# Chunked causal linear attention: a second state tile between the two chunks of a group

**Profile.** The page is one execution under the profiler, slowest core; times in us unless marked ns, Lnnn a source line. Parts: engine busy times, 40 slices in busy tenths (PEclk is TensorE's granted clock), DMA queues, the critical chain, the costliest instruction groups (busy, mean ns, idle before and its releaser), DMA issues.

```text
span 870.7 us, 18750 instructions
## 1 busy us (share of the span) xinstructions
PE 774.2 (89%) x5542; PEld 711.2 (82%) x5543; DVE 623.7 (72%) x1825; ACT 427.6 (49%) x875; POOL 310.1 (36%) x272
## 2 busy tenths in 40 slices
PE   4889998989898989670899999999997999999993
PEld 2657887878787878560899999899996999999983
DVE  6779898989898987773565765786557755566674
ACT  0535645464646463700556456545554555546560
POOL 1230226262626262345222332353225322223434
PEclk8889999999999999985899999999999899999997
DMA  8500203030303032136222443344325332222534
GB/s 271 163 24 2 74 1 122 0 122 0 122 0 122 0 123 75 50 129 203 79 45 43 89 93 57 75 127 91 55 41 143 99 49 49 46 40 47 136 84 110
DMA packets 52110, 69.64 MB, mean 80 GB/s; under 512 B 7536, under 2 KB 44400, under 8 KB 52080
## 3 DMA queue, kind: packets, MB, share of 16 engines
q0 software_dynamic: 18336, 35.93, 17.7%
q1 hardware_dynamic: 33168, 32.81, 12.4%
q10 hardware_dynamic: 576, 0.54, 0.2%
HBM read 44.78 MB, written 25.53 MB: 81 GB/s over the span
## 4 chain that ended last, share of the span: by engine, by line
PE 57%; issue 14%; DVE 13%; POOL 5%; DMA 4%; ACT 2%; DVEq 1%; SPq 1%; ACTq 0%; POOLq 0%
PE ff L438 5%; PE ff L440 5%; PE ff L439 5%; PE at L769 4%; PE at L768 4%; PE at L767 4%; PE at L438 4%; PE at L440 4%; PE at L439 4%; PE yp L767 3%; PE yp L768 3%; PE yp L769 3%; POOL slots L1674 2%; DMA slots<-h,pos_u 2%; DVE stats L1044 2%
## 5 line engine op out<-in xcount | busy, mean ns | idle before, releaser
L1767 POOL DMA_INDIRECT out<-xn,tok_u x70 | 120.5, 1722 | 245.0 <-DVE xn L1564 239.0
L1543 DVE TENSOR_TENSOR act_lo<-r_ring,act_hi 128x256 fp32r<-128x256 f32 (+1 forms) x256 | 117.5, 473 | 83.6 <-ACT act_hi L974 81.4
L438 PE MATMUL ff<-xt_hi,up_hi 128*128 128x256 f32 (+3 forms) x432 | 145.1, 336 | 15.2 <-ACT act_hi L974 5.7
L973 ACT ACTIVATE r_ring<-ff,b_cur 128x256 f32<-128x256 f32 (+1 forms) x140 | 73.7, 527 | 145.4 <-PE ff L440 144.1
L440 PE MATMUL ff<-xt_hi,up_lo 128*128 128x256 f32 (+3 forms) x432 | 139.2, 322 | 0.0
L439 PE MATMUL ff<-xt_lo,up_hi 128*128 128x256 f32 (+3 forms) x432 | 139.0, 322 | 0.0
L438 PEld LDWEIGHTS ff<-xt_hi,up_hi 128*128 128x128 f32 x432 | 82.5, 191 | 31.0 <-issue 13.0
L440 PEld LDWEIGHTS ff<-xt_hi,up_lo 128*128 128x128 f32 x432 | 82.5, 191 | 5.6
L768 PE MATMUL at<-down_lo,act_hi 128*128 128x256 f32 x304 | 86.0, 283 | 0.0
L767 PE MATMUL at<-down_hi,act_hi 128*128 128x256 f32 x304 | 86.0, 283 | 0.0
L769 PE MATMUL at<-down_hi,act_lo 128*128 128x256 f32 x304 | 86.0, 283 | 0.0
(11 more groups left out here) (293 smaller groups left out, 2235.4 us busy)
## 6 DMA issues: line engine op xcount, KB each, us to landing
hob<-slots SPq DMA_DIRECT2D x72, 132.0 KB
raw_down<-in_w POOLq DMA_DIRECT2D x9, 1024.0 KB, 6.5
raw_up<-in_w POOLq DMA_DIRECT2D x9, 1024.0 KB
xa<-in_x SPq DMA_DIRECT2D x18, 256.0 KB, 4.7
out<-x SPq DMA_DIRECT2D x16, 256.0 KB
xr<-in_x SPq DMA_DIRECT2D x14, 256.0 KB, 3.9
slots<-pad_rows SPq DMA_DIRECT2D x8, 264.0 KB, 4.7
out<-xn,tok_u POOLq DMA_INDIRECT x70
```

The source lines that it names most:

```text
L438: pe.matmul(dst, lh, rh, start=(k == 0), stop=False)
L973: act.activation(r_ring[:, m, 0:P * width], src, ACT.Relu, bias=b1_cur[:, m:m + 1])
L1543: V.tensor_tensor(r_lo[:, m, 0:P * width], r_ring[:, m, 0:P * width], r_hi[:, m, 0:P * width].bitcast(F32), ALU.subtract).then_inc(s["r_sp ...
L1767: G_.indirect_dma_start(out.rearrange("b n d -> (b n) d"), bass.IndirectOffsetOnAxis(ap=tok_u[:, t:t + 1], axis=0), y[:, t, :], None, boun ...
```

**Old kernel.**

- median of three runs: 872.46 us (871.77 to 875.89)
- profiled execution, its own time: 872.34 us
- span of the trace: 870.7 us
- TensorE matmul busy in the span: 774.2 us (89%)
- VectorE busy in the span: 623.7 us (72%)
- TensorE busy, 196 to 242 us: 43.11 of 46.00 us
- VectorE busy, 196 to 242 us: 40.68 of 46.00 us
- GpSimd busy, 196 to 242 us: 20.54 of 46.00 us
- granted TensorE clock, 196 to 242 us: 1.00

**Computes.**

```python
def step(carry, qkv):
    KV, Ks = carry
    q, k, v = qkv
    KV = KV + k[:, :, None] * v[:, None, :]
    Ks = Ks + k
    num = jnp.einsum('bf,bfd->bd', q, KV)
    den = jnp.sum(q * Ks, axis=-1, keepdims=True) + eps
    return ((KV, Ks), num / den)
...
x = x + attn_out
h = _layer_norm(x, ln2_w, ln2_b)
x = x + _linear(gelu(_linear(h, f1_w, f1_b)), f2_w, f2_b)
...
# then: modulate, choose 2 of 8 experts per token, run the experts, add the gated sum
```

**Modification.** A second tile, `middle`, holds the state after the first chunk of a group. The sum of keys times values of the first chunk is made ahead of the routing product, VectorE adds it to `state` to make `middle`, and the second chunk's queries are multiplied with `middle` in place of `state`. The cross block of the scores, its mask and its product with the values go. The second chunk's sum is made where the whole sum was made before, and is added to `middle` to make the next `state`. TensorE waits for the copied t3 tiles ahead of the first half of the carry, a wait that the routing product has anyway.

```diff
-        causal = sb("causal", [P, 3 * P])
+        causal = sb("causal", [P, 2 * P])
...
+        middle = sb("middle", [P, DV])
...
             def scores(a):
                 for b in range(B):
                     pe.wait_ge(s["v_ready"], a * B + b + 1)
-                    pe.matmul(AT[1 + b][:, 0:GB], keys[FEATS[b], 0:P], queries[b][FEATS[b], 0:GB], start=True, stop=True)
+                    pe.matmul(AT[1 + b][:, 0:P], keys[FEATS[b], 0:P], queries[b][FEATS[b], 0:P], start=True, stop=True)
                 for b in range(B):
-                    pe.matmul(AT[1 + b][:, GB:GB + P], keys[FEATS[b], P:GB], queries[b][FEATS[b], P:GB],
+                    pe.matmul(AT[1 + b][:, P:GB], keys[FEATS[b], P:GB], queries[b][FEATS[b], P:GB],
                               start=True, stop=True).then_inc(s["s_done"], 1)
...
             def attend(a):
-                pe.wait_ge(s["kt_copied"], a + 1)
                 for b, t, dst in ATTENDED:
                     pe.wait_ge(s["masked"], a * B + b + 1)
-                    pe.matmul(dst[:, 0:DV], probs[:, b, P * t:P * t + P], val[:, TT * b, :], start=True, stop=False)
-                    if t:
-                        pe.matmul(dst[:, 0:DV], probs[:, b, 2 * P:3 * P], val[:, TT * b + 1, :], start=False, stop=False)
+                    pe.matmul(dst[:, 0:DV], probs[:, b, P * t:P * t + P], val[:, TT * b + t, :], start=True, stop=False)
                 pe.wait_ge(s["state_ready"], a)
+                pe.wait_ge(s["middle_ready"], a + 1)
                 for b, t, dst in ATTENDED:
-                    pe.matmul(dst[:, 0:DV], queries[b][FEATS[b], P * t:P * t + P], state[FEATS[b], :],
+                    before = middle if t else state
+                    pe.matmul(dst[:, 0:DV], queries[b][FEATS[b], P * t:P * t + P], before[FEATS[b], :],
                               start=False, stop=True).then_inc(s["av_done"], 1)
 
-            def carry(a):
-                for t in range(TT):
-                    for b in range(B):
-                        last = pe.matmul(carry_bank[FEATS[b], 0:DV], kt[:, t, FEATS[b]], val[:, TT * b + t, :],
-                                         start=(t == 0), stop=(t == TT - 1))
+            def carry(a, t):
+                if t == 0:
+                    pe.wait_ge(s["kt_copied"], a + 1)
+                for b in range(B):
+                    last = pe.matmul(carry_bank[FEATS[b], :], kt[:, t, FEATS[b]], val[:, TT * b + t, :],
+                                     start=True, stop=True)
                 last.then_inc(s["kv_done"], 1)
...
                 if F:
                     ffn_up(i - 1, range(6, 7))
+                if A:
+                    if G:
+
+                        pe.wait_ge(s["t3_copied"], (i - 1) * KD)
+                    carry(i, 0)
                 if G:
                     route(i - 2)
...
                 if A:
-                    carry(i)
+                    carry(i, 1)
...
-                    V.tensor_tensor(probs[:, b, :], AT[1 + b][:, 0:3 * P], causal[:], ALU.mult).then_inc(s["masked"], 1)
+                    V.tensor_tensor(probs[:, b, :], AT[1 + b][:, 0:GB], causal[:], ALU.mult).then_inc(s["masked"], 1)
...
+            def middle_state(a):
+                dve.wait_ge(s["kv_done"], a * TT + 1)
+                dve.wait_ge(s["state_ready"], a)
+                V.tensor_tensor(middle[:], state[:], carry_bank, ALU.add).then_inc(s["middle_ready"], 1)
+
             def carry_state(a):
-                dve.wait_ge(s["kv_done"], a + 1)
-                V.tensor_tensor(state[:], state[:], carry_bank[:, 0:DV], ALU.add).then_inc(s["state_ready"], 1)
+                dve.wait_ge(s["kv_done"], a * TT + TT)
+                dve.wait_ge(s["middle_ready"], a + 1)
+                V.tensor_tensor(state[:], middle[:], carry_bank, ALU.add).then_inc(s["state_ready"], 1)
...
                 if NEXT and not first:
                     centre_x()
+                if A:
+                    middle_state(i)
                 if G:
                     best_two(i - 2)
```

More of the change, by code:

```diff
@@ L134, in adaln_moe_program @@
         h3t = raw_up[:, 0, :].rearrange("p (k n) -> p k n", k=KD)
-        probs = raw_up[:, 1, 0:2 * 384].rearrange("p (b n) -> p b n", b=B)
+        probs = raw_up[:, 1, 0:2 * GB].rearrange("p (b n) -> p b n", b=B)
         elu = sb_marked("elu", [P, GW])
@@ L223, in adaln_moe_program @@
         down_bank = [FF[0], FF[1], AT[0], YP]
-        carry_bank = TP[1]
+        carry_bank = TP[1][:, 0:DV]
         ATTENDED = ((0, 0, AT[0]), (1, 0, AT[2]), (0, 1, AT[1]), (1, 1, TP[0]))
@@ L242, in adaln_moe_program @@
                 t1_lo t2_lo h_ready hob_ready xn1_ready elu_min qk_ready
-                v_ready act_split gap_ready picked_ready pos_ready weights_ready masked h2_ready state_ready xn2_ready
+                v_ready act_split gap_ready picked_ready pos_ready weights_ready masked h2_ready state_ready xn2_ready middle_ready
                 ff2_read x2_ready h3_ready res_ready phase1_over xr_last rstd_a_ready rstd_b_ready
@@ L380, in _ @@
             sp.wait_ge(s["av_done"], NG * NT)
-            sp.wait_ge(s["kv_done"], NG)
+            sp.wait_ge(s["kv_done"], NG * TT)
             sp.dma_start(first_down[:], w2[0].rearrange("(m p) n -> p m n", p=P)).then_inc(s["ld_first"], 16)
@@ L893, in iteration @@
                     act.wait_ge(s["kt_done"], i + 1)
-                    act.wait_ge(s["kv_done"], i)
+                    act.wait_ge(s["kv_done"], i * TT)
                     act.activation(kt[:, 0:TT, :], AT[0][:, 0:GB].rearrange("p (t n) -> p t n", t=TT), ACT.Copy) \
@@ L1229, in values_out @@
             def values_out(a):
-                dve.wait_ge(s["kv_done"], a)
+                dve.wait_ge(s["kv_done"], a * TT)
                 for b in range(B):
@@ L1624, in _ @@
                                   pattern=[[-1, P]], channel_multiplier=1))
-            for o in (0, 2):
+            for o in range(TT):
                 step(G_.affine_select(out=causal[:, P * o:P * o + P], in_=causal[:, P * o:P * o + P],
```

**After the run.** About level: a run takes 0.31% less time than it did.

The change takes 871.12 us (median of 20 runs, 869.05 to 872.91) against 873.13 us for the kernel before (20 runs, 871.05 to 877.31). The ratio is 0.9969, 95% interval 0.9956 to 0.9982: 2.7 us less, 1.6 to 3.8 (the two medians lie 2.0 us apart; where this text gives a kernel's gain or loss in us beside a ratio, it is worked out from the ratio). The profiled execution took 871.24 us, its span is 869.6 us. TensorE is busy 764.2 us (774.2 before), VectorE 624.6 us (623.7 before).

The account below looks back on a forecast made before the run. The prediction took a loop through VectorE, GpSimd and a DMA to bound groups from the third on. With 1.2 us from six groups and some from the first two, together about 2.5 us, it forecast 870.0 us, range 866.0 to 873.5.

Parts of the forecast that it names:

- The loop through VectorE, GpSimd and the scatter binds, TensorE works in its shadow: Groups from the third on: VectorE's h3 waits for the scatter, issued behind VectorE's last statistics; 61.6 us in seven waits.
- TensorE's full saving: If TensorE were the limit: 1.07 us a group, 8.6 us over eight groups, giving 863.9 us; chance of faster 0.27.
- A steady group wins 0.2 us on VectorE, 1.2 us in six: VectorE's work inside the loop, groups from the third on: about 0.2 us less a group, 1.2 us for six.
- -0.25 + 0.42 - 0.34: VectorE per group, in us: two shorter masks, the added middle-state operation, and the denominators' wait that should go.
- The wait of 0.34 us at the denominators: VectorE's wait for the last attention products should go, 0.34 us, as those products end about half a microsecond earlier.
- In the first two groups no scatter binds, and some of the 1.07 us each should show: First two groups: part of TensorE's saving of 1.07 us a group should shorten them.
- the four value products: On TensorE, standing between, so the middle state should be ready before TensorE asks for it.
- The rival that would have made it slower: Early half carry delays the routing product 0.5 us; each group loses 0.67 us, 5.4 in all, 877.9 us; chance slower 0.08.

Follow-up runs that it names:

- +640: The change with a spare of 96 bytes put ahead of act_hi, against the kernel before: 872.98 us, ratio 0.9997 (0.9980 to 1.0014).

**Why the prediction was right in its number and wrong in its reasons.**

**The main cause.** The gain, 2.7 us by the ratio of 0.9969, does not come from the smaller attention. It comes from the expert phase, whose code is the same: it fell from 482.4 to 480.1 us in the profiled pair. Its 1,680 second-layer products follow one another more closely, one form of them every 118.3 ns in place of 120.0, all forms together every 116.8 in place of 118.3, which makes 2.5 us. They do so because the change moved their stationary tiles in memory by 544 bytes. With the old computation and only the addresses of the change, the ratio was 0.9981 (0.9962 to 0.9999) and the expert phase 480.2 us; with the change and every old tile at its old address, the ratio was 1.0025 (1.0005 to 1.0045) and the expert phase 482.7 us. With nothing but 32 bytes put ahead of these tiles, the ratio of the old kernel was 0.9975 (0.9953 to 0.9998). No step of the prediction had the addresses in it.

**"The loop through VectorE, GpSimd and the scatter binds, TensorE works in its shadow": right, as far as the runs show.** In the first phase, up to VectorE's last write of h3, TensorE's busy time fell by 8.9 us (343.3 to 334.4), and the phase became 1.2 us longer. Saved time came back as a wait for VectorE's `act_lo` ahead of and inside the second layer, 0.7 us before and 6.6 us after. With the cross block left out and nothing put in its place, 7.4 us less of TensorE's work bought 5.0 us (3.2 to 6.8); one addition of 0.42 us a group on VectorE, for which nothing waits, left 1.3 us of that (-0.7 to 3.4). TensorE's full saving, which would have given 863.9 us, did not come.

**"A steady group wins 0.2 us on VectorE, 1.2 us in six": this sum failed.** (Its terms, -0.25 + 0.42 - 0.34, make 0.17 us, 1.0 in six.) The work was sized well: a mask went from 551 to 416 ns (forecast 0.13 us less), and the added state took 0.41 us (forecast 0.42). The wait of 0.34 us at the denominators, which was to go in every group, was read from a group ahead of which the granted clock had fallen to 0.50. In groups 3 to 6 of nine profiled executions, those without such a fall have no such wait with the old attention, and VectorE's stretch from the masks to the state update takes 16.75 to 16.85 us before and 16.83 to 16.86 after: nothing is won. In groups behind such a fall the wait does go, but a wait for the routing product takes its place, and the mean is 17.43 us before and 17.35 after.

**"In the first two groups no scatter binds, and some of the 1.07 us each should show": this step failed.** Those groups became 2.0 us longer (67.43 to 69.46 us). The prediction took it that the four value products would cover the making of the middle state, and had only a steady group's rows. In the first groups VectorE is late with it, and TensorE has nothing else to do. TensorE's timeline after, in group 0 and group 1:

```profile
42.99 0.60 PE L618 MATMUL tp<-val,raw_up 128*128 128x258 f32 x2
48.38 0.45 PE L623 MATMUL at<-state,qk 64*128 64x258 f32 x1 [4.80 <-DVE middle L1336]
...
79.37 0.60 PE L618 MATMUL tp<-val,raw_up 128*128 128x258 f32 x2
81.11 0.45 PE L623 MATMUL at<-state,qk 64*128 64x258 f32 x1 [1.14 <-DVE middle L1336]
```

In group 0 VectorE first prepares the rows of the next group, and makes the middle state at 47.82 us, after that work. Counted from the group's mask, the products with the state start 7.29 us later in all five executions of the change, and 5.1 to 6.1 us later with the old attention, although the change has fewer value products ahead of them. In group 1 it is 10.2 us in place of 9.3.

**The rival that would have made it slower** said that the early half of the carry delays the routing product, that VectorE's choice of experts waits for it, and that each group loses 0.67 us, 5.4 in all. Its wait came, but only behind a fall of the granted clock: 11 of 13 such groups wait 0.2 to 1.0 us for the routing product. With the cross block left out, the carry undivided and the same addition on VectorE, none of the groups 3 to 6 waited so. It costs less than the rival had it, since the wait at the denominators goes in exchange. With every old tile at its old address the change is slower by 2.2 us (0.4 to 3.9), and the first two groups account for 2.5 us in that run's profile.

**So 870.0 us against 871.12 us was right by luck:** 2.0 us lost in the first groups where about 1.3 were to be won, nothing won in the steady groups, and 2.3 us won in a phase that the prediction left out. What stays open: the pieces of the profiled pair add up to its own 1.1 us, not to 2.7, and a second measurement of the change gave a ratio of 0.9988 (0.9970 to 1.0007). The cost of 2.2 us does not show at other addresses: where the tiles lie as in the change, the ratio is 0.9969 and 0.9988 with the new attention and 0.9981 with the old one, and at the two fastest starts found it is 0.9898 with the new one and 0.9904 with the old. So the runs show that the new attention is no gain; whether it is a loss, and how large the gain is beyond the shorter expert phase, they do not decide.

**What to carry to other kernels.**

When a change adds, drops or resizes a tile, it moves all tiles behind it: compare the spacing of the products in a stretch whose code did not change before any gain is put down to the computation, and time the change once with the old addresses. A wait read from one group need not stand in every group: look at several, and at the granted clock ahead of each. Work taken from an engine that waits for another is worth what it removes from the other's waits; look for the new wait that takes it up. A round trip between engines has to be priced in the first iterations too, where no other work covers it.

**What the runs showed of the hardware that was not expected.**

The place of the stationary tiles in SBUF, moved here together with the small tiles behind them, changes how fast products of the same shape follow one another: 120.0 ns with `act_hi` where it was, 118.3 ns 32 bytes higher, 115.2 ns 64 bytes higher, at a granted clock of 1.00 (2.4 GHz) in the stretch from 500 to 600 us in the runs with and without the 64 bytes. The 64 bytes alone took the kernel from 874.05 us to 866.10 us; a spare that small beat every change of the computation tried here.

The Trainium skill, page "SBUF — State Buffer", section "Operand start alignment", lets an fp32 operand start at any multiple of 4 bytes, and says that this is a matter of what is allowed, not of speed. All starts here are such multiples, and the spacing differs by up to 6 ns in 120.

What in the address decides was not settled. The start modulo 64 bytes fell (+64 is not like 0), and modulo 128 fell as well (+640 and 0 agree modulo 128, and have 118.4 and 120.0 ns). What held in two runs of two is that +64, in the kernel before, and +576, in the change with a spare of 32 bytes, are the fast ones (115.2 and 114.2 ns); they differ by 512 bytes. With +64 the first-layer products, none of whose tiles had moved, ran closer as well (`at<-xt_lo,up_hi` 117.7 to 115.9 ns). So the start of a product's own tiles is not all that counts; what else does, no run separated.
